# Cross attention on eight cores: the context and denominator products of a head regrouped from five batches to four, and twelve or thirteen key tiles in the run sums

### Which function is being tuned?

```python
B, Q, T, H = 4, 512, 1601, 1024;  NH, NKV, HD, R = 32, 8, 32, 16
def _lora_linear(x, W, A, B):
    return x @ W + 2.0 * (x @ A @ B)
q = _lora_linear(hidden_states, Wq, Aq, Bq)      # 32 heads of 32
k = _lora_linear(traces, Wk, Ak, Bk)             # 8 heads, each used by 4 query heads
v = _lora_linear(traces, Wv, Av, Bv)
scores = einsum('bhqd,bhtd->bhqt', q, k) / sqrt(HD)
attn = softmax(scores, axis=-1)                  # over 1601 keys
context = einsum('bhqt,bhtd->bhqd', attn, v)
out = hidden_states + _lora_linear(context, Wo, Ao, Bo)
```

### Which lines change?

Each head of the first seven now has denominator units for three run sums alone (it had two single tiles and three run sums); tiles 0 and 12 are added to the runs, tile 0 by an accumulating DMA of 65 rows, tile 12 by a GpSimd add. Thirteen context units and three denominator units are laid out as four batches of four, behind slots 6, 9, 0 and 3 (of the next head); before they stood behind slots 5, 8, 10, 0 and 3. The denominator unit of run 0 moves from slot 0 to the head of the batch at slot 3. The last head keeps the two single units and has five, in the closing part. The slots with a second pair change from 1, 6 and 11 to 1, 4 and 7. The order of the adds changes, the split of the result (`attn_low`) comes directly behind the division, and ScalarE's half of it one slot earlier.

```diff
--- before.py
+++ after.py
@@ -64,41 +64,45 @@
 HEAD = 23
 
 KEY_ORDER = (NT - 1, *range(NT - 1))
-EXTRA_PAIRS = (1, 6, 11)
+EXTRA_PAIRS = (1, 4, 7)
 assert NT + len(EXTRA_PAIRS) == PAIRS
-RUNS = ((1, 2, 5, 8), (3, 4, 6, 9), (7, 10, 11))
-SINGLES = (0, 12)
-BY_DMA = (5, 6, 8, 9)
-ADD_ORDER = ((0, 2), (1, 4), (0, 5), (1, 6), (0, 8), (1, 9), (2, 10), (2, 11))
+RUNS = ((1, 2, 0, 5, 8), (3, 4, 6, 9), (7, 10, 11, 12))
+BY_DMA = (0, 5, 6, 8, 9)
+ADD_ORDER = ((0, 2), (0, 0), (1, 4), (1, 6), (0, 5), (1, 9), (0, 8), (2, 10), (2, 11), (2, 12))
 ADDS = sum(t not in BY_DMA for _, t in ADD_ORDER)
 MOVES = [sum(t in BY_DMA for t in r) for r in RUNS]
-SUMMED = {t for r in RUNS for t in r}
-
-
-def added_up_to(tile):
-
-    run = next(j for j, r in enumerate(RUNS) if tile in r)
-    tile = max(tile, RUNS[run][1])
+
+
+LAST_ALONE = (0, 12)
+LAST_RUNS = tuple(tuple(t for t in r if t not in LAST_ALONE) for r in RUNS)
+LAST_ADD_ORDER = tuple(add for add in ADD_ORDER if add[1] not in LAST_ALONE)
+LAST_BLOCKS = ((None, 0), (None, 12), (0, None), (1, None), (2, None))
+
+
+def added_up_to(tile, last):
+
+    runs, order = (LAST_RUNS, LAST_ADD_ORDER) if last else (RUNS, ADD_ORDER)
+    run = next(j for j, r in enumerate(runs) if tile in r)
+    if tile == runs[run][0]:
+        tile = runs[run][1]
     if tile in BY_DMA:
-        return "moved", run, 16 * (1 + sum(t in BY_DMA for r, t in ADD_ORDER[:ADD_ORDER.index((run, tile))] if r == run))
-    return "added", run, 1 + sum(t not in BY_DMA for _, t in ADD_ORDER[:ADD_ORDER.index((run, tile))])
-
-
-CONTEXTS = {5: (0, 1, 2), 8: (3, 4, 5, 6), 10: (7, 8), NT: (9, 10, 11), NT + 3: (12,)}
-BLOCKS = {10: ((None, 0),), NT: ((0, None),), NT + 3: ((None, 12), (1, None), (2, None))}
+        return "moved", run, 16 * (1 + sum(t in BY_DMA for r, t in order[:order.index((run, tile))] if r == run))
+    return "added", run, 1 + sum(t not in BY_DMA for _, t in order[:order.index((run, tile))])
+
+
+CONTEXTS = {6: (0, 1, 2, 3), 9: (4, 5, 6, 7), NT: (8, 9, 10, 11), NT + 3: (12,)}
+BLOCKS = {NT + 3: (0, 1, 2)}
 BATCH_SLOTS = {at % NT for at in (*CONTEXTS, *BLOCKS)}
-BLOCK_ORDER = [block for at in sorted(BLOCKS) for block in BLOCKS[at]]
-RUN_BLOCK = {run: i for i, (run, _) in enumerate(BLOCK_ORDER) if run is not None}
-SINGLE_BLOCK = {tile: i for i, (_, tile) in enumerate(BLOCK_ORDER) if tile is not None}
+BLOCK_ORDER = [run for at in sorted(BLOCKS) for run in BLOCKS[at]]
 NB = len(BLOCK_ORDER)
 assert [t for at in sorted(CONTEXTS) for t in CONTEXTS[at]] == list(range(NT))
-assert sorted([*SUMMED, *SINGLES]) == list(range(NT)) and sorted(SINGLE_BLOCK) == sorted(SINGLES)
-assert sorted(RUN_BLOCK) == list(range(len(RUNS)))
+assert sorted(t for r in RUNS for t in r) == list(range(NT)) and sorted(BLOCK_ORDER) == list(range(len(RUNS)))
+assert sorted([*LAST_ALONE, *(t for r in LAST_RUNS for t in r)]) == list(range(NT))
 
 COPY_SLOT = 3
 RECIP_SLOTS = (4, 5, 6)
-DIVIDE_BEHIND, LOW_BEHIND = 5, 9
-HIGH_SLOT = 9
+DIVIDE_BEHIND, LOW_BEHIND = 5, 5
+HIGH_SLOT = 8
 MAX_SLOTS = (8, 8, 10, 10)
 NSB = 3
 
@@ -288,7 +292,7 @@
 
         def summed(n, tile):
 
-            how, run, count = added_up_to(tile)
+            how, run, count = added_up_to(tile, n == NKV - 1)
             if how == "moved":
                 return moved[run], n * MOVES[run] * 16 + count
             return added, n * ADDS + count
@@ -439,15 +443,15 @@
                 add_values(i)
 
             def add_tile(n, j, tile):
-                run = RUNS[j]
-                i = run.index(tile)
+                run = (LAST_RUNS if n == NKV - 1 else RUNS)[j]
+                i, rows = run.index(tile), rows_of(KEY_ORDER[tile])
                 if i == 1 and n >= 1:
-                    pool.wait_ge(denom_done, (n - 1) * NB + RUN_BLOCK[j] + 1)
+                    pool.wait_ge(denom_done, (n - 1) * NB + BLOCK_ORDER.index(j) + 1)
                 pool.wait_ge(exp_done, exps(n, tile))
                 if i > 1:
                     pool.wait_ge(*summed(n, run[i - 1]))
                 if tile in BY_DMA:
-                    nc.gpsimd.dma_start(run_sum[:, j, :], probs[:, tile, :], accum_op=ALU.add).then_inc(moved[j], 16)
+                    nc.gpsimd.dma_start(run_sum[0:rows, j, :], probs[0:rows, tile, :], accum_op=ALU.add).then_inc(moved[j], 16)
                 else:
                     nc.gpsimd.tensor_tensor(run_sum[:, j, :], probs[:, run[0], :] if i == 1 else run_sum[:, j, :],
                                             probs[:, tile, :], ALU.add).then_inc(added, 1)
@@ -462,9 +466,9 @@
                                         ALU.subtract).then_inc(attn_lo, 1)
 
             for n in range(NKV):
-                for i, (j, tile) in enumerate(ADD_ORDER):
+                for i, (j, tile) in enumerate(LAST_ADD_ORDER if n == NKV - 1 else ADD_ORDER):
                     add_tile(n, j, tile)
-                    if (n, i) == (0, 1):
+                    if (n, tile) == (0, 4):
                         add_values(NT - 1)
                     if n >= 1 and tile == DIVIDE_BEHIND:
                         divide(n - 1)
@@ -587,10 +591,7 @@
                 if n >= 1:
 
                     act.wait_ge(context_done, (n - 1) * NT + t + 1)
-                    if t in SUMMED:
-                        act.wait_ge(*summed(n - 1, t))
-                    else:
-                        act.wait_ge(denom_done, (n - 1) * NB + SINGLE_BLOCK[t] + 1)
+                    act.wait_ge(*summed(n - 1, t))
                 for h in range(HALVES):
                     j = n * TILES + t * HALVES + h
                     act.wait_ge(second_ready, j + 1)
@@ -600,7 +601,7 @@
             def copy_context(n):
 
                 act.wait_ge(context_done, (n + 1) * NT)
-                act.wait_ge(denom_done, (n + 1) * NB)
+                act.wait_ge(denom_done, (NKV - 1) * NB + len(LAST_BLOCKS) if n == NKV - 1 else (n + 1) * NB)
                 if n >= 1:
                     act.wait_ge(attn_done, n)
                 nc.scalar.activation(context[:, :, :].rearrange("p c q -> p (c q)"), bank[7], ACT.Copy).then_inc(context_copied, 1)
@@ -967,25 +968,26 @@
                                             skip_group_check=True)
                 last.then_inc(context_done, 1)
 
-            def denominators(n, block):
-                run, tile = block
+            def denominators(n, run, tile=None, stop=False):
                 if run is None:
                     pe.wait_ge(exp_done, exps(n, tile))
                     source, rows = probs[:, tile], rows_of(KEY_ORDER[tile])
                 else:
-                    pe.wait_ge(*summed(n, RUNS[run][-1]))
+                    pe.wait_ge(*summed(n, (LAST_RUNS if n == NKV - 1 else RUNS)[run][-1]))
                     source, rows = run_sum[:, run], P
                 for h in range(GH):
                     last = nc.tensor.matmul(denom_ps[h * HD:(h + 1) * HD, :], ones[0:rows, :],
                                             source[0:rows, h * QN:(h + 1) * QN], start=False,
-                                            stop=block == BLOCK_ORDER[-1], skip_group_check=True)
+                                            stop=stop, skip_group_check=True)
                 last.then_inc(denom_done, 1)
 
             def batch(n, at):
+                for run in BLOCKS.get(at, ())[:1]:
+                    denominators(n, run)
                 for t in CONTEXTS.get(at, ()):
                     context_tile(n, t)
-                for which in BLOCKS.get(at, ()):
-                    denominators(n, which)
+                for run in BLOCKS.get(at, ())[1:]:
+                    denominators(n, run, stop=run == BLOCK_ORDER[-1])
 
             def o_product(u, k):
                 if u == 0:
@@ -1039,11 +1041,11 @@
             batch(NKV - 1, NT)
             for t in CONTEXTS[NT + 3]:
                 context_tile(NKV - 1, t)
-            for which in BLOCKS[NT + 3][:-1]:
-                denominators(NKV - 1, which)
+            for run, tile in LAST_BLOCKS[:-1]:
+                denominators(NKV - 1, run, tile)
             for u in range(UN):
                 o_product(u, O_TILES)
-            denominators(NKV - 1, BLOCKS[NT + 3][-1])
+            denominators(NKV - 1, *LAST_BLOCKS[-1], stop=True)
 
             def o_lora(u):
                 qt, nn = divmod(u, H // BANK)
```

### Where does the old version spend its time?

One profiled execution on the slowest core, in us unless ns is written; L12 is line 12 of the kernel. 1 busy time (PEld: TensorE's weight loads), 2 busy tenths in 40 slices (PEclk: granted clock), 3 DMA queues, 4 the chain that ended last, 5 costly groups with the idle time before them and its releaser, 6 DMA issues.

```text
span 330.2 us, 6048 instructions; the slowest of 8 cores (326.6 to 330.2 us)
## 1 busy us (share of the span) xinstructions
PE 312.0 (94%) x2404; PEld 231.2 (70%) x2404; DVE 205.4 (62%) x273; ACT 190.7 (58%) x368; POOL 137.1 (42%) x106
## 2 busy tenths in 40 slices
PE   3689979999999999999999999999999999999995
PEld 3688969999998987655665665655655565676674
DVE  2349895405667998667766776777767665640053
ACT  4256583416731136677675876867856767965610
POOL 2000160110330113675576377466475746746600
PEclk9899999999999999999999999999999999999999
DMA  6996959999065000494791991982995806945733
GB/s 154 242 289 210 285 144 305 235 240 297 4 170 120 0 0 2 87 187 108 134 211 34 173 195 30 190 174 54 170 242 130 168 0 125 198 127 111 145 126 130
DMA packets 22635, 49.07 MB, mean 149 GB/s; under 512 B 2768, under 2 KB 12496, under 8 KB 22608
## 3 DMA queue, kind: packets, MB, share of 16 engines
q1 hardware_dynamic: 18000, 31.92, 35.8%
q0 software_dynamic: 4608, 16.78, 27.8%
HBM read 23.82 MB, written 3.15 MB: 82 GB/s over the span
## 4 chain that ended last, share of the span: by engine, by line
PE 78%; DMA 9%; ACT 4%; DVE 3%; POOL 2%; SPq 1%; issue 1%; ACTq 0%; POOLq 0%
PE first L938 17%; PE bank L951 15%; PE bank L965 15%; PE first L998 7%; DMA wq_raw<-in_wq 6%; PE bank L979 5%; PE bank L860 5%; PE bank L850 4%; PE first L860 3%; PE bank L862 2%; POOL chunk L426 2%; ACT probs L597 2%; PE first L850 2%; DMA ctx_raw<-in_ctxT 2%; DMA k_stack<-keys 2%; PE first L862 1%
## 5 line engine op out<-in xcount | busy, mean ns | idle before, releaser
L716 DVE TENSOR_REDUCE part_max<-first 128x1 f32<-128x804 f32 x128 | 122.1, 987 | 35.7 <-PE first L938 34.1
L597 ACT ACTIVATE probs<-bank 128x512 f32<-128x512 f32 (+1 forms) x208 | 110.2, 599 | 46.5 <-PE bank L951 38.3
L938 PE MATMUL first<-k_stack,q_stack 96*128 96x402 f32 x256 | 73.8, 370 | 1.1 <-DMA k_stack<-keys 0.8
L951 PE MATMUL bank<-q_stack,k_stack 128*128 128x512 f32 (+1 forms) x208 | 72.4, 412 | 2.3 <-ACT probs L597 2.3
L452 POOL TENSOR_TENSOR run_sum<-probs 128x1024 f32<-128x1024 f32 x24 | 59.6, 2484 | 32.6 <-ACT probs L597 32.5
L938 PEld LDWEIGHTS first<-k_stack,q_stack 96*128 96x128 f32 x256 | 42.2, 189 | 26.7 <-DVE part_max L716 14.0
L965 PE MATMUL bank<-probs,values 128*32 128x256 f32 (+1 forms) x832 | 53.2, 384 | 0.0
L951 PEld LDWEIGHTS bank<-q_stack,k_stack 128*128 128x128 f32 (+1 forms) x208 | 37.9, 185 | 15.7 <-ACT probs L597 11.3
L450 POOL DMA_DIRECT2D run_sum<-probs x32 | 27.7, 867 | 40.7 <-DMA run_sum<-probs 32.0
L965 PEld LDWEIGHTS bank<-probs,values 128*32 128x32 f32 (+1 forms) x832 | 23.0, 109 | 23.2 <-ACT probs L597 8.3
L820 PE MATMUL first<-x_parts,chunk 128*128 128x256 f32 x192 | 28.8, 313 | 9.6 <-ACT chunk L485 5.2
(11 more groups left out here) (85 smaller groups left out, 334.8 us busy)
## 6 DMA issues: line engine op xcount, KB each, us to landing
run_sum<-probs POOLq DMA_DIRECT2D x32, 512.0 KB, 5.6
k_stack<-keys SPq DMA_DIRECT2D x24, 201.0 KB, 4.4
wq_raw<-in_wq SPq DMA_DIRECT2D x7, 512.0 KB, 10.4
ctx_raw<-in_ctxT SPq DMA_DIRECT2D x16, 192.0 KB, 7.6
q_stack<-q_scr SPq DMA_DIRECT2D x24, 128.0 KB, 4.3
wo_raw<-in_wo SPq DMA_DIRECT2D x5, 512.0 KB, 5.2
wq_raw<-in_wkv SPq DMA_DIRECT2D x8, 256.0 KB, 4.2
ctx_raw<-in_ctxT SPq DMA_DIRECT2D x16, 128.0 KB, 4.3
```

What stands on the lines that cost most here:

```text
L597: nc.scalar.activation(probs[0:rows, t, h * BANK:(h + 1) * BANK], second[j % NSB][0:rows, :], ACT.Exp, scale=SCALE).then_inc(exp_done, 1)
L716: nc.vector.tensor_reduce(part_max[:, u, half:half + 1], first[:, 2 * half:2 * half + 2, 0:CH], AX.XY, ALU.max).then_inc(first_read, 1)
L938: last = nc.tensor.matmul(first[:, c, 0:CH], q_stack[n % NS][0:S3, u * P:(u + 1) * P], k_stack[n % NS][0:S3, c * CH:(c + 1) * CH], start=T ...
L951: nc.tensor.matmul(second[j % NSB][0:rows_of(kt), :], k_stack[n % NS][:, kt * P:kt * P + rows_of(kt)], q_stack[n % NS][:, h * BANK:(h + 1) ...
```

### How fast was the old version?

| | |
|---|---|
| time, median of 3 | 332.36 us (332.3 to 333.21) |
| profiled execution: time / span of the core shown | 332.36 us / 330.2 us |
| spans of the 8 cores | 326.6 to 330.2 us |
| busy over the span: PE / DVE / ACT / POOL | 312.0 / 205.4 / 190.7 / 137.1 us |
| chain that ended last, by engine | PE 78%, DMA 9%, ACT 4%, DVE 3%, POOL 2% |
| window 205 to 230 us: PE / DVE / ACT / POOL busy | 24.65 / 18.24 / 17.96 / 16.05 us of 25 |
| granted TensorE clock there | 1.00 |
| one head, first accumulating DMA at 204.56 us to the next head's at 227.83 us | 23.27 us |
| denominator matmuls (L979), instructions | 320, two for each matmul: 40 units |

### Did it help?

The kernel now needs 1.1% more time.

The changed kernel takes 336.22 us (median of 4, 335.44 to 336.78) beside 332.33 us (median of 4) for the kernel before: ratio 1.0112, 95% interval 1.0085 to 1.0139. It is slower by 3.9 us. In the changed kernel the run sums hold thirteen tiles in heads 0 to 6 and eleven in head 7; before, they held eleven in every head.

A forecast was written before the change was run, and what follows sets the result against it. TensorE was taken to bound the attention stage. A head of 21.7 us would give 11 us less over seven heads; discounted to 1.0 to 1.1 us a head, 7.5 us in all: 324.8 us, range 321.0 to 329.5.

The forecast's parts named there:

- A denominator unit costs 0.43 us of TensorE: Attention stage, TensorE: each denominator unit costs 0.43 us, so taking 14 away saves 6.0 us.
- A batch of four takes 1.87 us: Attention stage, TensorE: a batch of four units takes 1.87 us; a head has four batches, 7.5 us.
- The second pair in slot 4: Slot 4: VectorE waits for the copied context, so the next pair waits for its banks, about 0.4 us a head.
- The stretch of four slots: Between batches of a head: one four-slot stretch takes about 3.9 us, beside three stretches of 3.4 us.
- GpSimd's loop: GpSimd, first to last add of a head: 21 to 22 us where TensorE needs 22; about 1 us slack.
- The stated way to a slower kernel: Overlapping accumulating DMAs land in 7 us, GpSimd's loop exceeds 24, slot 3 units wait: about 337 us; slower 0.06.

### Why was the prediction wrong?

It forecast 324.8 us, 7.5 less than before, in a range of 321.0 to 329.5, and gave 90% to faster; the kernel takes 336.22 us, 3.9 more than before. The main cause of that outcome is the new spacing of the batches: with only the regrouping applied to the kernel before, and its denominators left as they were, a middle head took 24.2 instead of 23.25 us and seven heads 6.16 us more.

The runs split the change of the seven heads into three steps (sums of us from the first to the last slot 0 score matmul, on one core of each kernel and as the mean of its cores 0 to 3). The second step also has tile 12's add, the new order of the adds and the earlier split.

```
                                              one core         mean of cores 0 to 3
kernel before                                 161.47           161.5
 + regrouping alone                           167.63  +6.16    167.6  +6.1
 + 14 units less, tile 0's DMA left out       161.95  -5.68    162.2  -5.4
 + tile 0's DMA (= the changed kernel)        165.12  +3.17    164.6  +2.4
```

The last step differs most between cores: over its eight cores the changed kernel's sums run from 163.4 to 166.6.

- A denominator unit costs 0.43 us of TensorE, 14 of them 6.0 us. Right: with the new spacing on both sides, removing them gave 0.83 to 0.91 us in each of heads 1 to 6.
- A batch of four takes 1.87 us, four of them 7.5 us a head. Right: 4 x 1.86.
- The second pair in slot 4 costs about 0.4 us, as VectorE waits there for the copied context. Right: the stretch of slots 4 to 6 takes 3.89 us, the other three-slot ones 3.44, and TensorE's weight loads wait there 0.37 and 0.41 us for VectorE. But the kernel before had lost about 0.4 us at this place too (2.44 us for slots 4 and 5, 2.06 for slots 9 and 10), so this adds next to nothing to a head.
- The stretch of four slots would take about 3.9 us. This is the step that failed. It was worked out from TensorE's rows alone, three slots and two more score matmuls. Measured: 5.16 us. Eight exponentials and two copies of maxima occupy ScalarE for 5.01 us without a gap, and only three score banks lie between the engines. Before, two of the copies ran beside the batch behind slot 8 and the other two began as the batch behind slot 10 ended, and never more than three slots lay between two batches. Without the 1.26 us missing here the four stretches would come to 14.7 us, no more than the five of before. By that estimate they are 8.8 us over seven heads, the greater part of the 11.4 us between forecast and result. Doubling the copies there made a middle head 0.9 us longer; moving them ahead of the batch shortened it by up to 0.6 us.
- GpSimd's loop would take 21 to 22 us, with 1 us of slack. Under-sized: 22.9 us. Two landings were counted at 5.35 us each; the second takes 6.3 us, with another run's DMA in flight, and each add has a lag of about half a microsecond to its semaphore. What its added DMA costs directly was left out of the sum. In head 1 TensorE waited 1.80 us for a sum that landed 8.2 us after its issue, beside loads of keys and queries (0.7 to 1.8 us over the eight cores). In head 6 a late division held ScalarE for 1.35 us. Leaving tile 0's DMA out gave back 3.17 us on the core shown (2.4 in the mean of cores 0 to 3) and nothing in the middle heads.
- The stated way to a slower kernel, run sums that hold the units in every head and a loop of over 24 us, 337 us, met the time but not the cause. In the changed kernel the sums are late in head 1 alone by more than 0.3 us; they would be in almost every head had the old spacing been kept, as a kernel with the new sums in the old five batches showed (332.3 beside 328.8 us on the same four cores). There one head's loop was 23.8 us, with a landing of 7.2 us.

So the gain of nearly 6 us was real. The new spacing alone cost more than that, and tile 0's DMA came on top. Neither relief alone beat the kernel before (copies moved: 1.1 us more on cores 0 to 3; tile 0's DMA left out, so that its keys are missing in the denominators: ratio 1.0046); both together gave 0.9952. Head 6's loss lies in the late division: in one execution of the changed kernel tile 0's DMA landed in 6.2 us on four cores, ScalarE waited about 1.4 us for the division and the head took 25.8 to 25.9 us, and on the other four it landed in 4.8 us, nothing waited and the head took 24.6 to 24.9. Two things stay open. That the loads beside it made head 1's landing late is argued from their place in time, and no run changed the number of banks.

### What carries over to other kernels?

Batches of work that need only TensorE are also the pauses in which its consumers catch up. Before moving or merging them, add up each consumer's work between two batches, the small copies included, and not TensorE's alone; how much may pile up depends, by the kernel's waits, on the number of banks between the two (three here; no run changed it). And when the bounding engine is relieved, work out the loops of the others to the same tenth of a microsecond: here ScalarE held a middle head at 23.3 us and GpSimd's loop stood at 22.9, where TensorE needed about 22.1 (an estimate: four batches of 1.86, stretches of 3.44, 3.44, 3.89 and about 3.9), so each single relief left the kernel slower than before the change. The Trainium skill, page "Perfetto Trace Analysis", section "Optimization Strategies", advises, when the matmul engine is idle and waits for others, to optimize those that block the critical path. The trace agrees, with TensorE's 0.30 and 0.52 us waits on the exponentials in a middle head; to get below the old time it took a relief of two engines, not one.

### What did the hardware show that was not expected?

- An accumulating DMA of half the bytes was hardly quicker: 260 KB landed in 4.8 us (median of 7), 512 KB in 5.3 us (median of 32), but those of tiles 6 and 9 in heads 2 to 4, of 512 KB too, in 4.6 us. The Trainium skill, page "DMA: Bandwidth & Descriptors", section "Anatomy of one DMA — SWDGE (gpsimd) path", fits 2.0 us and one more for each 436 KB; an estimate by it would be 2.6 and 3.2 us. The trace's medians, from issue to landing, are 2.1 to 2.2 us above it and decide.
- One of the 512 KB ones took 8.2 us where six loads of queries and keys were issued in the 6 us behind it.
- A wait can cost more than itself. With the copies moved, TensorE stood idle for 1.67 us for a late sum; its granted clock was 1.00 before, 0.50 in the 1.6 us after it (1.2 GHz of 2.4) and 0.60 in the next 2 us, and that batch took 3.4 us instead of 1.86. The changed kernel had a wait of 1.80 us at the same place on one core, and its granted clock stayed at 1.00; on another of its cores a wait of 1.44 us was followed by 3.5 us at 0.51, and that head took 26.49 us. So the length of the wait alone does not tell.
